# Turns through the shared PSUM bank spread over the steps, V tiles between two of them, and a bank wait moved to its first use

**Trace summary.** The page is one execution under the profiler, slowest core; times in us unless marked ns, Lnnn a source line. Parts: engine busy times, 40 slices in busy tenths (PEclk is TensorE's granted clock), DMA queues, the critical chain, the costliest instruction groups (busy, mean ns, idle before and its releaser), DMA issues. The chain is left out here.

```text
span 2011.6 us, 31249 instructions
## 1 busy us (share of the span) xinstructions
PE 1868.5 (93%) x12737; PEld 984.1 (49%) x12737; DVE 932.1 (46%) x2459; ACT 814.0 (40%) x1472; POOL 145.6 (7%) x157
## 2 busy tenths in 40 slices
PE   6999999999999999999988999998999999999998
PEld 2444444444444446556544444444444444565564
DVE  6864464455355244344317605624542562443332
ACT  3554454455445432222325534544453554322221
POOL 2000000000000031011030100100000000210000
PEclk8999999999999999999999999999999999999999
DMA  5000000000000242000010000000000013300000
GB/s 187 18 1 1 1 1 2 1 1 1 1 1 27 44 131 75 1 1 0 1 32 1 1 1 1 1 1 1 1 1 1 1 33 75 107 22 1 22 21 22
DMA packets 47102, 42.37 MB, mean 21 GB/s; under 512 B 14512, under 2 KB 35504, under 8 KB 46704
## 3 DMA queue, kind: packets, MB, share of 16 engines
q1 hardware_dynamic: 46960, 40.36, 6.9%
HBM read 35.31 MB, written 5.05 MB: 20 GB/s over the span
## 5 line engine op out<-in xcount | busy, mean ns | idle before, releaser
L791 ACT ACTIVATE probs<-banks 128x512 f32<-128x512 f32 (+1 forms) x768 | 362.1, 523 | 246.3 <-PE banks L637 246.2
L627 PE MATMUL banks<-k_t,scaled_out 31*128 31x512 f32 (+3 forms) x2048 | 384.1, 470 | 0.0
L637 PE MATMUL banks<-q,k_t 32*128 32x512 f32 (+3 forms) x2048 | 384.1, 470 | 0.0
L925 DVE TENSOR_REDUCE qp<-banks 128x1 f32<-128x512 f32 (+3 forms) x512 | 220.3, 483 | 300.7 <-PE banks L627 300.6
L921 DVE CUSTOM_DVE_ANT_0 banks<-banks,tri 128x512 f32<-128x512 f32 (+3 forms) x512 | 239.0, 518 | 128.0 <-PE banks L627 128.0
L1319 PE MATMUL banks<-x_hi,gu 128*128 128x512 f16 (+1 forms) x704 | 268.5, 381 | 0.0
L1319 PE MATMUL banks<-x_lo,gu 128*128 128x512 f16 (+1 forms) x704 | 266.8, 379 | 0.0
L611 PE MATMUL banks<-tri_t,ident_b 128*128 128x128 bf16 (+1 forms) x768 | 181.7, 242 | 28.6 <-DVE qp L921 24.9
L627 PEld LDWEIGHTS banks<-k_t,scaled_out 31*128 31x128 f32 x2048 | 168.0, 184 | 78.0 <-issue 21.4
L1487 DVE SCALAR_TENSOR_TENSOR hid<-banks,scale_gu,hid 128x512 f32<-128x512 f32 (+1 forms) x88 | 65.9, 748 | 248.2 <-PE banks L1325 244.1
L637 PEld LDWEIGHTS banks<-q,k_t 32*128 32x128 f32 x2048 | 168.0, 184 | 12.1 <-issue 5.4
(11 more groups left out here) (170 smaller groups left out, 2245.2 us busy)
## 6 DMA issues: line engine op xcount, KB each, us to landing
wide<-in_gate_q_t SPq DMA_DIRECT2D x20, 256.0 KB, 3.1
wide<-in_up_q_t SPq DMA_DIRECT2D x20, 256.0 KB, 3.5
wide<-in_down_q_t SPq DMA_DIRECT2D x20, 256.0 KB, 4.2
x<-in_Wqkv_t SPq DMA_DIRECT2D x4, 768.0 KB, 9.1
x<-in_x SPq DMA_DIRECT2D x1, 3072.0 KB, 11.2
out<-x SPq DMA_DIRECT2D x3, 1024.0 KB, 4.3
wide<-gate_up_b_parts SPq DMA_DIRECT2D x8, 352.0 KB, 5.6
x<-in_x SPq DMA_DIRECT2D x1, 1024.0 KB, 5.7
```

Source lines behind the costliest of these rows:

```text
L627: t = pe.matmul(dst[:, o:o + w], q1[r:r + ROWS_S, n % 2, i * P:(i + 1) * P], k_t[r:r + ROWS_S, n % 3, 0:w], start=(masked_by_vector(p) and ...
L637: t = pe.matmul(dst[:, o:o + w], k_t[r:r + ROWS_T, n % 3, j * P:(j + 1) * P], q2[r:r + ROWS_T, n % 2, S - w:S], start=False, stop=last, sk ...
L791: act.activation(probs[:, (b * PAIRS + p) % 3, h, o:o + w], room(("T", b, head_unit(p, part, h)))[:, 0:w], ACT.Exp).then_inc(p_ready, 1)
L925: t = dve.tensor_reduce(top, src[:, o:o + w], AX.X, ALU.max, negate=True)
```

**Timings so far.**

- median of 3 runs: 2009.8 us (2009.27 to 2014.1)
- profiled execution: 2013.4 us, span 2011.6 us, mean granted TensorE clock 0.991
- PE (TensorE matmul) busy: 1868.5 us, 93%
- DVE (VectorE) busy: 932.1 us, 46%
- ACT (ScalarE) busy: 814.0 us, 40%
- POOL (GpSimd) busy: 145.6 us, 7%

**Computes.**

```python
x = x + attn_a(layernorm(x)); x = x + ffn(layernorm(x))
x = x + attn_b(layernorm(x)); x = x + ffn(layernorm(x))

def attn_a(x):                       # 32 heads of 16
    q, k, v = split(clip(x @ Wqkv.T, -8, 8))
    q, k = layer_norm(q) * q_w + q_b, layer_norm(k) * k_w + k_b
    s = q @ k.T / 4 + slope[h] * (key_pos - query_pos)
    return (softmax(causal(s)) @ v) @ Wout.T

def attn_b(x):                       # the same heads, biases, no norm of q and k
    q, k, v = x @ Wq.T + bq, x @ Wk.T + bk, x @ Wv.T + bv
    return (softmax(causal(q @ k.T / 4)) @ v) @ Wo.T + bo
```

**Change tried.**

- The attention output is turned one tile a step in steps 3 to 6 (before: two a step in 3 and 4), and the next batch's input in steps 12 to 15 as before, but not at the end of the step: in even steps after the first masks, where `turn_q` stands in odd steps, and in odd steps in the third part, where the turn of the values stands in even ones. ScalarE's and VectorE's copies move with them.
- VectorE's work for the next input moves: statistics two tiles a step in steps 6 and 7, the inverse in step 8, scaling one tile a step in steps 8 to 11 (before: one tile a step in 6 to 9, inverse in 10, all four scalings at the end of 11).
- At the seam between batches V tile 10 is projected between `turn_q` and `turn_k`, which leaves tile 11 behind `turn_k` (before: both behind it).
- For the pairs whose S tile has no mask matmul of its own (`masked_by_vector`, steps 4 to 11), the wait for its bank moves from `masks` to just before the tile's first product.

The order in which the banks are used is rewritten to match. Cut from the diff: that list (`turn_uses`), and the same moves in the kernel's start.

```diff
--- before.py
+++ after.py
@@ -363,6 +363,15 @@
             def sent(b, s):
                 return (b - 1, s // 2 - 2) if b >= 1 and s in (4, 6, 8, 10) else None
 
+            def attn_turned(b, s):
+                return (b - 1, s - 3) if b >= 1 and 3 <= s < 7 else None
+
+            def norm_turned(b, s):
+                return s - 12 if b < B and 12 <= s < 16 else None
+
+            def pair_of_tiles(m):
+                return 2 * m, 2 * m + 1
+
             def masked_by_vector(p):
                 return 4 <= p < 12
 
...
@@ -502,10 +512,16 @@
                     slots_taken = [0]
                     turns_taken = [0]
 
-                    def take(use):
+                    def take(use, wait=True):
                         n = slots_taken[0]
                         assert SLOT_USES[n] == use
                         slots_taken[0] += 1
+                        if wait:
+                            wait_until_free(use)
+                        return room(use)
+
+                    def wait_until_free(use):
+                        n = SLOT_AT[use]
                         if n >= 6:
                             kind, b, i = SLOT_USES[n - 6]
                             if kind == "S":
...
@@ -598,7 +613,8 @@
 
                     def masks(b, p, part, turned, h):
                         if p is not None:
-                            dst, o, w = take(("S", b, head_unit(p, part, h))), (3 * P, 2 * P, P)[part], (1, 2, 1)[part]
+                            dst = take(("S", b, head_unit(p, part, h)), wait=not masked_by_vector(p))
+                            o, w = (3 * P, 2 * P, P)[part], (1, 2, 1)[part]
                             if not masked_by_vector(p):
                                 pe.matmul(dst[:, o:o + w * P], ident_b[:], tri[:, S - P:S - P + w * P], start=True, stop=False,
                                           skip_group_check=True)
@@ -624,6 +640,8 @@
                                 if p is not None:
                                     n, r = quad(b, p // 2), (2 * (p % 2) + h) * HW
                                     dst = room(("S", b, head_unit(p, part, h)))
+                                    if masked_by_vector(p) and at == 0:
+                                        wait_until_free(("S", b, head_unit(p, part, h)))
                                     t = pe.matmul(dst[:, o:o + w], q1[r:r + ROWS_S, n % 2, i * P:(i + 1) * P],
                                                   k_t[r:r + ROWS_S, n % 3, 0:w],
                                                   start=(masked_by_vector(p) and at == 0),
@@ -682,23 +700,28 @@
                                               start=(k == 0), stop=(k == NK - 1))
                             t.then_inc(out_ready, 1)
 
+                    def turn_norm(b, k):
+                        take_turn(("norm", b + 1, k))
+                        norm.turn(pe, Q0 + b + 1, k, TURN_BANK)
+
                     def step(b, s):
                         p, turned = scored(b, s), turning(b, s)
                         projecting = s >= PAIRS and b + 1 < B
-                        sending = s in (3, 4) and b >= 1
                         if projecting:
-                            project(b + 1, 2 * (s - PAIRS))
+                            project(b + 1, pair_of_tiles(2 * (s - PAIRS)))
                         masks(b, p, 0, turned, 0)
                         if next_quad(b, s) is not None:
                             turn_q(b, next_quad(b, s))
+                        if s % 2 == 0 and attn_turned(b, s) is not None:
+                            turn_attn(*attn_turned(b, s))
+                        if s % 2 == 0 and norm_turned(b, s) is not None:
+                            turn_norm(b, norm_turned(b, s))
                         if ending(b, s) is not None:
                             values(*ending(b, s), (1, 2, 3))
                         masks(b, p, 0, turned, 1)
                         products(b, p, 0, turned)
-                        if sending:
-                            turn_attn(b - 1, 2 * (s - 3))
                         if projecting:
-                            project(b + 1, 2 * (s - PAIRS) + 1)
+                            project(b + 1, pair_of_tiles(2 * (s - PAIRS) + 1))
                         masks(b, p, 1, turned, 0)
                         if next_quad(b, s) is not None:
                             turn_k(b, next_quad(b, s))
@@ -706,25 +729,25 @@
                             turn_q_with_max(b, maxed_quad(b, s))
                         masks(b, p, 1, turned, 1)
                         products(b, p, 1, turned)
-                        if sending:
-                            turn_attn(b - 1, 2 * (s - 3) + 1)
                         masks(b, p, 2, turned, 0)
                         if starting(b, s) is not None:
                             values(*starting(b, s), (0,))
+                        if s % 2 == 1 and norm_turned(b, s) is not None:
+                            turn_norm(b, norm_turned(b, s))
+                        if s % 2 == 1 and attn_turned(b, s) is not None:
+                            turn_attn(*attn_turned(b, s))
                         if ending(b, s) is not None:
                             turn_values(*ending(b, s))
                         masks(b, p, 2, turned, 1)
                         products(b, p, 2, turned)
-                        if 12 <= s < 16 and b < B:
-                            take_turn(("norm", b + 1, s - 12))
-                            norm.turn(pe, Q0 + b + 1, s - 12, TURN_BANK)
                         if sent(b, s) is not None:
                             output(b - 1, (sent(b, s)[1],))
                         if s == STEPS - 1 and b + 1 < B:
-                            project(b + 1, 4)
+                            project(b + 1, (8, 9))
                             turn_q(b + 1, 0)
+                            project(b + 1, (10,))
                             turn_k(b + 1, 0)
-                            project(b + 1, 5)
+                            project(b + 1, (11,))
 
                     if not is_b:
                         pe.wait_ge(made, 3)
...
@@ -806,36 +830,38 @@
                     def step(b, s):
                         turned = turning(b, s)
                         projecting = s >= PAIRS and b + 1 < B
-                        sending = s in (3, 4) and b >= 1
                         if projecting:
-                            evacuate(b + 1, 2 * (s - PAIRS))
+                            evacuate(b + 1, pair_of_tiles(2 * (s - PAIRS)))
                         if next_quad(b, s) is not None:
                             copy_q(b, next_quad(b, s))
+                        if s % 2 == 0 and attn_turned(b, s) is not None:
+                            copy_attn(*attn_turned(b, s))
+                        if s % 2 == 0 and norm_turned(b, s) is not None:
+                            norm.high(act, Q0 + b + 1, norm_turned(b, s), TURN_BANK)
                         if ending(b, s) is not None:
                             copy_values(*ending(b, s))
                         if turned is not None:
                             exps(*turned, 0)
-                        if sending:
-                            copy_attn(b - 1, 2 * (s - 3))
                         if projecting:
-                            evacuate(b + 1, 2 * (s - PAIRS) + 1)
+                            evacuate(b + 1, pair_of_tiles(2 * (s - PAIRS) + 1))
                         if next_quad(b, s) is not None:
                             copy_k(b, next_quad(b, s))
                         if maxed_quad(b, s) is not None:
                             copy_q_with_max(b, maxed_quad(b, s))
                         if turned is not None:
                             exps(*turned, 1)
-                        if sending:
-                            copy_attn(b - 1, 2 * (s - 3) + 1)
+                        if s % 2 == 1 and attn_turned(b, s) is not None:
+                            copy_attn(*attn_turned(b, s))
+                        if s % 2 == 1 and norm_turned(b, s) is not None:
+                            norm.high(act, Q0 + b + 1, norm_turned(b, s), TURN_BANK)
                         if turned is not None:
                             exps(*turned, 2)
-                        if 12 <= s < 16 and b < B:
-                            norm.high(act, Q0 + b + 1, s - 12, TURN_BANK)
                         if s == STEPS - 1 and b + 1 < B:
-                            evacuate(b + 1, 4)
+                            evacuate(b + 1, (8, 9))
                             copy_q(b + 1, 0)
+                            evacuate(b + 1, (10,))
                             copy_k(b + 1, 0)
-                            evacuate(b + 1, 5)
+                            evacuate(b + 1, (11,))
 
                     if not is_b:
                         for k in range(NK):
...
@@ -948,8 +975,12 @@
                     def step(b, s):
                         p = scored(b, s)
```

(54 more changed lines are left out.)

**Effect.** Faster: a run takes 1.5% less time than it did.

The change makes the kernel faster: 1982.9 us (median of 4 runs, 1978.3 to 1985.2) against 2012.0 us before (4 runs beside it), ratio 0.985, 95% interval 0.983 to 0.988. That is 29 us, 1.5%; the forecast was 56.5 us.

The account below looks back on a forecast made before the run. TensorE, busy 93% of the span, was taken to bound both attention phases, so each microsecond of wait removed should come off. Terms of 8 + 8 + 11.5 + 7.5 + 5.5 + 16 = 56.5 us gave 1953 us, range 1937 to 1978 us.

Parts of the forecast that it names:

- the bank wait: S tile's wait for VectorE's maxima, moved behind the T mask: 16 of 24.9 us in 90 waits saved.
- the output's turns: Two output turns a step collide with turns of q and k; one a step avoids it: 11.5 of 11.8 us.
- the input's turns and the seam: Next batch's input turns and the V tile between batches: terms of 8, 8, 7.5 and 5.5 us saved.
- The terms for x_lo: Input's turn at the end of steps 12 and 15, moved forward: 8 of 10.4 us and 8 of 8.5 us saved.
- the seam: Between batches, the V tile covers the copy of q: 7.5 of 7.7 us saved.
- the values' turn: Input's turns waiting behind turns of the values: 5.5 of 5.6 us saved.
- the rival of the forecast: Moved wait splits many of 192 four-product groups into successive pairs: 115 us added, about 2068 us; slower by over 0.3%: 0.03.

**Why the direction was right and the size was not.**

**What made the kernel faster.** TensorE bounds both attention phases and waits often and briefly. The change moves its transposes through the one shared bank to places where fewer others need that bank at once. The largest part came from the next batch's input and the seam between batches: steps 11 to 15 got 22.9 us shorter over all batches in the traces (in a middle batch 2.07 us in step 12 and 2.09 us from step 15 to the next batch). Waits of 10.4, 7.7 and 5.6 us went from the list of the kernel before, and one of 8.5 us fell to 4.0. The moved bank wait (the wait for an S tile's bank, put behind the mask of the T tile) gave 7 to 9 us: with it alone put back the kernel took 1992.1 us instead of 1982.9. All of it is 29 us, 2012.0 to 1982.9 us, where 56.5 us were forecast.

The traces differ by 30.9 us, 25.6 less than forecast. Of that 8.2 us belong to the bank wait, 6.9 to the output's turns, 6.1 to the input's turns and the seam, and 5.5 to a slower start that the forecast did not have, less 1.1 us gained elsewhere. The first three have one thing in common: a listed wait was priced without asking for the release behind it. For the bank wait runs show this; for the other two it is read from rows of the traces.

**The bank wait: 16 us forecast, 9.2 measured (7.8 by the steps).** This is the step that failed most clearly, and the only one of the three tried by runs of its own. A T tile holds the scores turned and an S tile the same scores unturned; both need banks of the same ring. The forecast took the 24.9 us in which masks of T tiles waited for VectorE's maxima of an S tile, and held that a wait moved behind a 0.27 us mask is gone up to those 0.27 us. It asked only what the moved wait would be worth, not what the mask waits for next. The mask needs a bank of its own, which ScalarE's exponentials free, and those ended just before the maxima. At the place that was looked at closely the mask came 0.81 us after the start of the turn ahead of it before, and 0.72 us with the change. With the maxima over half the keys it still came after 0.72 us, with ScalarE's bank freed after half an exponential after 0.51 us, with both after 0.50 us. So at least 0.31 us were to be had there and the change took 0.09; as the kernel with the wait alone put back shows, steps 5 to 11 gained 0.07 to 0.12 us each from the moved wait, and step 4 0.22. The runs bear this out as a whole, against 1982.9 us: 1976.2 us with the shorter maxima, 1976.7 us with the earlier release, 1963.8 us with both. The two are not one queue throughout: in odd steps the maxima alone gained nothing and in even steps as much as the release, 0.2 us each.

**The input's turns and the seam: 29 us forecast, 22.9 in the traces.** The terms for x_lo (VectorE's part of the copy of the turned input, which frees the shared bank), the seam and the values' turn were right in kind. One wait stayed in part: of the 8.5 us in which the projection waits for x_lo the forecast took 8, and 4.0 are left, 0.7 us each in place of 1.4. Two waits came back. The turn of step 13 now stands late in its step and that of step 14 early in its own, 2.07 us apart, and the second waits 0.44 us for x_lo of the first: 4.3 us of such waits against 0.8. And the S masks of the steps in which TensorE makes them kept their bank wait in the old place; they now wait 16.9 us for VectorE, against 11.1. All three are read from traces; no run tried one by itself, and that the moved turns are what lengthened the last is not shown.

**The output's turns: 11.5 us forecast, 4.6 in the trace.** The forecast took all but 0.3 us of the 11.8 us in which turns of q and k waited for ScalarE's copy of a turned output. In attention A steps 3 to 5 are 1.52, 1.47 us shorter and 0.88 us longer, close to that: 2.11 us a batch with the bank wait's share. In attention B step 4 shortens by only 0.56 us in the last batch, against 1.47, although it was as long before (10.66 us). There VectorE is late: it adds a bias while it copies the V tiles, which takes 2.49 us for four, where attention A takes 1.42, and the maxima come behind it.

```profile
232.72 1.42 DVE L939 TENSOR_SCALAR v_aug<-wide 128x512 f32<-128x512 f32 x4
...
1533.47 2.49 DVE L936 TENSOR_TENSOR v_aug<-wide,bias_v 128x512 f32<-128x512 f32 x4
```

Before, TensorE stood 1.04 us at the same place for the output's copy and so hid this. This is read from rows and not tried by a run, but the sizes agree: the moved bank wait is not the cause, since with it alone put back TensorE stands there for the same maxima, 1.37 us and in attention A 0.31, as much more as the four copies take longer.

```profile
1546.89 0.28 PE L627 MATMUL banks<-tri_t,ident_b 128*128 128x256 bf16 x1 [1.37 <-DVE qp L946]
```

In the changed kernel the rival of the forecast happened there: the S product of the second head waits inside the group of four, which splits.

```profile
1206.54 0.48 PE L645 MATMUL banks<-k_t,scaled_out 31*128 31x384 f32 x1
1207.23 0.58 PE L645 MATMUL banks<-k_t,scaled_out 31*128 31x384 f32 x1 [0.20 <-DVE qp L948]
```

The list of waits has 0.8 us in 4 places for it, against the 115 us that the forecast gave it if many of the 192 groups split. TensorE starts matmuls in order, so behind such a wait the T product, whose own bank is free, stands too. By the Trainium skill, TensorE: Matmul & The Clock Gate, The mechanism, matmuls start and end strictly in program order; the trace agrees: the pair at 1207.23 us starts behind the wait together. In two batches of attention B a low stretch of the clock also fell on the output product of step 4, which took 5.37 and 4.93 us instead of 3.70. The two steps are 1.7 and 1.5 us longer than step 4 of the last batch; without that the output's turns would have given about 7.8 us and not 4.6.

**The clock at the start: not in the forecast.** With the V tile between the turns of q and k the 1.0 us wait before the first batch goes, and from 63.4 us on TensorE's granted clock is at its lower level of 1.2 GHz for 17 us; steps 0 to 3 of the first batch take 8.6 us longer. With the start's order alone put back (the last two V tiles behind both turns) that stretch is gone, and in a second trace of the kernel before it is not there either: five traces with the new order have it, three with the old one do not. What the start itself gives back is 3.1 us in this pair of traces, but between 0.7 and 3.5 us from trace to trace, and the timed difference is 3.5 us, with overlapping runs. So it is shown that the start's order brings the lower clock there; its price is known only roughly.

What stays open is why the granted clock falls there, how much of the rest of the shortfall is where the few other low stretches happen to lie, and what the waits that came back at the input's turns would be worth if they went.

**What to carry to other kernels.**

An instruction that waits for several buffers shows only the last release; before a wait is priced, look for the next release behind it. Here that was ScalarE's, which let the mask go only 0.09 us sooner than VectorE's had, and in attention B VectorE's maxima, which stood behind the output's copy. Listed waiting is no price: 32.1 us of it were worth 7 to 9 us, because a moved wait is passed on to the next instruction that needs a buffer. Where one bank serves several engines' copies, look at its users across the step's border too: two turns one step apart by count were 2 us apart in time.

**What the runs showed of the hardware.**

The granted clock fell while the engine was busy. In the changed kernel TensorE was busy for 10.00 of 10 us between 50 and 60 us and 27.42 of 30 us in the next window, whose mean clock was 0.72. With the old order of the start it was busy for 8.99 of 10 us between 50 and 60 us, and the clock stayed at 1.00. The idle time is much the same in both, 1.0 us from 53.3 us on with the old order and 1.1 us from 60.4 us on with the new one, about 2 us before the fall; what differs is where it lies. The Trainium skill, TensorE: Matmul & The Clock Gate, What's actually happening, describes the lower level as the idle one, entered after idle time; this case's trace does not agree, as 1.1 us was the longest idle time of TensorE between 50 us and the fall.

Products that use different rows of the array run beside each other, and a late bank of one holds back what stands behind it in the order. Where all banks were free, the S and T products of two heads started within 0.02 us of each other. Where one was late, the second head's pair started 1.1 us behind the first's (1207.23 and 1206.12 us).
